# Computing y for two units in one go: a reordering of the mixer's pipeline in a state-space block

## The edit

The y matmuls of two units (both halves of one pair of heads) stand together in quarter 13 + 4j; the transposes of these two stand in quarters 9 + 4j and 10 + 4j, the gating in 14 + 4j and 15 + 4j. A third slot each of the decays, of x and of the gate goes with it (the slots of x and gate are the buffers of B and C, free by then), and a second PSUM bank for y. Decay and dt tables by token go through DRAM, written once in the prologue and read once per group, in place of three VectorE copies per group. In VectorE's order the mask of B times C and the adds of the group before move ahead of the gather, and the adds are spread over other quarters.

```diff
+def pair_at(t, offset):
+    for late in (0, 1):
+        x = t - offset + late * QUARTERS
+        if x >= 0 and x % 4 == 0 and x // 4 < J:
+            return late, x // 4
+    return None
+
+def member_at(t, first):
+    for n in (0, 1):
+        at = pair_at(t, first + n)
+        if at:
+            return at[0], 2 * at[1] + n
+    return None
+
+ADD_QUARTERS = [11, 12, 13, 15, 17, 19, 20, 23]
...
-        dec = sb("dec", [P, 2, 4, 3, P])
+        dec = sb("dec", [P, 3, 4, 3, P])
...
-        y_bank = ps[:, BANK_Y, :]
+        def y_bank(u):
+            return ps[:, BANK_Y if u % 2 == 0 else BANK_BC if u < UNITS - 1 else BANK_X, :]
+        def dec_slot(g, u):
+            return (g * UNITS + u) % 3
+        def x_tokens(j, lo, hi):
+            return bs[:, lo:hi] if j % 3 == 2 else xs[:, j % 3, lo:hi]
+        def z_tokens(j, lo, hi):
+            return cs[:, lo:hi] if j % 3 == 2 else zs[:, j % 3, lo:hi]
+        c_g, dt_g, d0_g = tok_g[:, 0:TT, :], tok_g[:, TT:2 * TT, :], tok_g[:, 2 * TT:TOK, :]
...
+                def load_tables(g):
+                    wait(sp, s_exp, g * 2 * UNITS)
+                    wait(sp, s_xdt, g * UNITS)
+                    sp.dma_start(tok_g[:, :, :].rearrange("p a h -> p (a h)"), tables[g]).then_inc(s_tab, 16)
...
-                def y_of(g, u):
-                    if u == 0:
-                        pe.wait_ge(s_xdt, g * UNITS + 1)
-                    wait(pe, s_g, g * UNITS + u)
-                    for b in range(2):
-                        pe.wait_ge(s_m, g * 2 * UNITS + 2 * u + b + 1)
...
+                def y_of(g, j):
+                    pe.wait_ge(s_xdt, g * UNITS + 2 * j + 2)
+                    if j == 0:
+                        wait(pe, s_mean, g)
+                    wait(pe, s_g, g * UNITS + 2 * j)
+                    pe.wait_ge(s_m, 2 * (g * UNITS + 2 * j + 2))
+                    for u in (2 * j, 2 * j + 1):
...
-                        at = unit_at(t, 11)
+                        at = pair_at(t, 13)
                         if at and (late if at[0] else new):
                             y_of(g - at[0], at[1])
-                        at = unit_at(t, 8)
+                        at = member_at(t, 9)
                         if at and (late if at[0] else new):
                             transpose_x(g - at[0], at[1])
...
-                        at = unit_at(t, 12)
+                        at = member_at(t, 14)
                         if at and (late if at[0] else new):
                             gated(g - at[0], at[1])
...
-                        at = unit_at(t, 9)
+                        at = member_at(t, 14)
+                        if at and (late if at[0] else new):
+                            gate_y(g - at[0], at[1])
+                        at = member_at(t, 10)
                         if at and (late if at[0] else new):
                             times_dt(g - at[0], at[1])
-                        at = unit_at(t, 12)
-                        if at and (late if at[0] else new):
-                            gate_y(g - at[0], at[1])
...
-                            if t == 5:
-                                slices(g)
...
+                        if new and 5 <= t < 9:
+                            mask_b_c(g, t - 5)
+                        if new and late and t in ADD_QUARTERS:
+                            add_group(g - 1, ADD_QUARTERS.index(t))
                         at = out_at(t, new)
                         if at and (late if at[0] else new):
                             gather(g - at[0], at[1], last=not new)
-                        if new and 5 <= t < 9:
-                            mask_b_c(g, t - 5)
...
-                        if new and late and 17 <= t < 25:
-                            add_group(g - 1, t - 17)
...
-                            if t == 15 + 8 * p - (QUARTERS if p == 3 else 0) and (late if p == 3 else new):
+                            if t == (16 + 8 * p) % QUARTERS and (late if p == 3 else new):
                                 split_out(g - (p == 3), p)
```

More of the change, by code:

```diff
@@ L62 @@
 CONVS = 4 + UNITS
+TOK = 2 * TT + B
 OPS = 8 * J // 2
@@ L114, in wait, with build @@
         eng.wait_ge(sem, value)
-def build(nc, x, w_in, w_out, w_gate, w_up, w_down, decays, out):
+def build(nc, x, w_in, w_out, w_gate, w_up, w_down, decays, tables, out):
     with ExitStack() as whole:
@@ L129, in build @@
         acc = keep("acc", [P, TT, HID])
-        c_tok = keep("c_tok", [P, TT, H])
-        dt_tok = keep("dt_tok", [P, TT, H])
-        d0_tok = keep("d0_tok", [P, B, H])
         mask = keep("mask", [P, P])
@@ L144, in build, with prologue @@
         s_wlo = sem("s_wlo")
[L145 to L152, removed]
+        prologue(nc, ps, xn_hi, xn_lo, acc, mask, ident, ones1, w_raw, w_hi, w_lo, par,
+                 s_wraw, s_whi, s_wlo, x, w_in, w_gate, w_up, w_down, decays, tables)
+        mixer(nc, ps, xn_hi, xn_lo, acc, mask, ident, ones1, w_raw, w_hi, w_lo, par,
+              s_wraw, s_whi, s_wlo, w_in, w_out, decays, tables, out)
+def prologue(nc, ps, xn_hi, xn_lo, acc, mask, ident, ones1, w_raw, w_hi, w_lo, par,
+             s_wraw, s_whi, s_wlo, x, w_in, w_gate, w_up, w_down, decays, tables):
     with ExitStack() as ctx:
@@ L177, in prologue @@
         ones = sb("ones", [P, P])
+        tok = sb("tok", [P, G, TOK, HG])
         dtp = sb("dtp", [P, EXTRA])
@@ L216, in prologue @@
         s_decays = sem("p_decays")
+        s_tables = sem("p_tables")
         s_gp = sem("p_gp")
@@ L268, in _ @@
                 sp.dma_start(decays.rearrange("g j e t -> (g j e) t"), d_e[:, :]).then_inc(s_decays, 16)
+                sp.wait_ge(s_tok, TRANSPOSES)
+                sp.dma_start(tables.rearrange("g p a -> p g a"), tok[:, :, :, :].rearrange("p g a h -> p g (a h)")
+                             ).then_inc(s_tables, 16)
                 sp.wait_ge(s_decays, 16)
+                sp.wait_ge(s_tables, 16)
             @block.gpsimd
@@ L477, in _ @@
                         act.wait_ge(s_tr, f + 1)
-                        dst = (c_tok[:, 0:4, :], c_tok[:, 4:8, :], dt_tok[:, 0:4, :], dt_tok[:, 4:8, :],
-                               d0_tok[:, :, :])[f]
-                        act.activation(dst, ps[:, f % 2, :].rearrange("p (a h) -> p a h", a=4),
+                        act.activation(tok[:, :, 4 * f:4 * f + 4, :].rearrange("p g a h -> p a g h"),
+                                       ps[:, f % 2, :].rearrange("p (a g h) -> p a g h", a=4, g=G),
                                        ACT.Copy).then_inc(s_tok, 1)
@@ L645, in _, with mixer @@
                         dt_step(e - 8)
-def mixer(nc, ps, xn_hi, xn_lo, acc, c_tok, dt_tok, d0_tok, mask, ident, ones1, w_raw, w_hi, w_lo, par,
-          s_wraw, s_whi, s_wlo, w_in, w_out, decays, out):
+def mixer(nc, ps, xn_hi, xn_lo, acc, mask, ident, ones1, w_raw, w_hi, w_lo, par,
+          s_wraw, s_whi, s_wlo, w_in, w_out, decays, tables, out):
     with ExitStack() as ctx:
@@ L672, in mixer @@
         c_row = sb("c_row", [P, 2, 2, HT])
-        c_g = sb("c_g", [P, TT, HG])
-        dt_g = sb("dt_g", [P, TT, HG])
-        d0_g = sb("d0_g", [P, B, HG])
+        tok_g = sb("tok_g", [P, TOK, HG])
         mean = sb("mean", [P, TT])
@@ L690, in mixer @@
         s_row = [sem(f"s_row{i}") for i in range(2)]
-        s_slices = sem("s_slices")
+        s_tab = sem("s_tab")
         s_bc = sem("s_bc")
@@ L752, in load_rows @@
                                  ).then_inc(s_row[u % 2], 16)
+                def load_tables(g):
+                    wait(sp, s_exp, g * 2 * UNITS)
+                    wait(sp, s_xdt, g * UNITS)
+                    sp.dma_start(tok_g[:, :, :].rearrange("p a h -> p (a h)"), tables[g]).then_inc(s_tab, 16)
                 def group(g, late):
                     for a in range(TILES):
+                        if a == 6:
+                            load_tables(g)
                         if a >= 6:
@@ L794, in project @@
                     mm.then_inc(s_proj, 1)
-                def y_of(g, u):
-                    if u == 0:
-                        pe.wait_ge(s_xdt, g * UNITS + 1)
-                    wait(pe, s_g, g * UNITS + u)
-                    for b in range(2):
-                        pe.wait_ge(s_m, g * 2 * UNITS + 2 * u + b + 1)
[L804 to L812, removed]
+                def y_of(g, j):
[5 more added lines that the diff above has]
+                    for u in (2 * j, 2 * j + 1):
+                        d = dec_slot(g, u)
+                        for b in range(2):
+                            for e in range(2):
+                                pe.matmul(y_bank(u)[e * HP:(e + 1) * HP, b * S:(b + 1) * S],
+                                          xdt[:, u % 2, 2 * b, e, :],
+                                          dec[:, d, 2 * b + e, 0:2, :], start=True, stop=False)
+                            for e in range(2):
+                                mm = pe.matmul(y_bank(u)[e * HP:(e + 1) * HP, b * S + P:(b + 1) * S],
```

(70 more changed lines are left out.)

## The computation

```python
proj = einsum('bsd,ed->bse', x, in_proj_w)          # gate, (hs, B, C), dt
hBC  = silu(causal_conv(hBC, conv_w) + conv_b)
dt   = clip(softplus(dt + dt_bias), 0, 100)
xch  = hs * dt                                      # x times dt, per head
Y_diag = einsum('bzlhn,bzshn,bhzls,bzshp->bzlhp', C, B, L, xch)
...
y = Y_diag + Y_off + hs * D
g = y * silu(gate)
out = g * rsqrt(mean(g * g, per group) + EPS) * norm_w
return einsum('bsi,oi->bso', out, out_proj_w)
```

## The kernel as it stood

| what | value |
|---|---|
| median of 3 runs | 1656.68 us (1656.33 to 1657.52) |
| profiled execution | 1655.24 us, span 1653.5 us |
| TensorE busy | 1612.9 us, 98% |
| VectorE busy | 1263.3 us, 76% |
| ScalarE busy | 1174.6 us, 71% |
| GpSimd busy | 1068.9 us, 65% |
| y matmuls, 256 columns | 1024 instructions |
| y matmuls, 128 columns | 1024 instructions |
| transposes of x | 512 instructions |

### One profiled run, no edit

One profiled execution on the slowest core, in us unless ns is written; L12 is line 12 of the kernel. 1 busy time (PEld: TensorE's weight loads), 2 busy tenths in 40 slices (PEclk: granted clock), 3 DMA queues, 4 the chain that ended last, 5 costly groups with the idle time before them and its releaser, 6 DMA issues.

```text
span 1653.5 us, 24938 instructions
## 1 busy us (share of the span) xinstructions
PE 1612.9 (98%) x8436; PEld 1251.3 (76%) x8436; DVE 1263.3 (76%) x1801; ACT 1174.6 (71%) x2876; POOL 1068.9 (65%) x686
## 2 busy tenths in 40 slices
PE   7999999999999999999999999999999999999997
PEld 5677877777777777777777777777777877777775
DVE  7962777777877688787878687777878687776876
ACT  5411797858787687858787688858786688858783
POOL 1900387747777477747786577747786577747785
PEclk9999999999999999999999999999999999999999
DMA  7000332223222232223231232223232232222221
GB/s 275 1 26 1 96 97 92 88 65 98 82 91 64 77 101 91 79 65 103 78 103 54 79 100 91 79 68 104 82 95 67 73 97 90 77 71 97 84 83 65
DMA packets 65568, 137.58 MB, mean 83 GB/s; under 512 B 5313, under 2 KB 5313, under 8 KB 65441
## 3 DMA queue, kind: packets, MB, share of 16 engines
q1 hardware_dynamic: 65440, 135.98, 25.7%
HBM read 133.34 MB, written 2.62 MB: 82 GB/s over the span
## 4 chain that ended last, share of the span: by engine, by line
PE 58%; DVE 16%; ACT 7%; POOL 5%; issue 4%; DVEq 0%; ACTq 0%; POOLq 0%
PE ps L791 33%; PE ps L805 5%; PE ps L855 5%; PE ps L854 5%; PE ps L853 4%; DVE acc L1113 3%; DVE wo_lo L1084 3%; DVE cv L1017 3%; PE ps L820 2%; ACT dec L939 2%; PE ps L809 2%; ACT cv L924 1%; POOL g_lo L1190 1%; POOL ssq L1196 1%; POOL dec L1181 1%
## 5 line engine op out<-in xcount | busy, mean ns | idle before, releaser
L1181 POOL TENSOR_TENSOR dec<-dec,cb 128x768 f32<-128x768 f32 x256 | 493.9, 1929 | 254.2 <-ACT dec L949 252.4
L1017 DVE SCALAR_TENSOR_TENSOR cv<-ps,par,cv 128x510 f32<-128x510 f32 (+2 forms) x456 | 340.1, 746 | 144.5 <-ACT cv L924 133.7
L791 PE MATMUL ps<-xn_hi,w_hi 128*128 128x512 f32 x1152 | 340.4, 417 | 1.1 <-PEq L243 1.1
L939 ACT ACTIVATE dec<-c_row,c_g 128x128 f32<-128x128 f32 x1024 | 324.8, 390 | 0.0
L791 PE MATMUL ps<-xn_lo,w_hi 128*128 128x512 f32 x1152 | 316.5, 396 | 0.0
L791 PE MATMUL ps<-xn_hi,w_lo 128*128 128x512 f32 x1152 | 315.7, 396 | 0.0
L1190 POOL TENSOR_TENSOR g_lo<-zs,g_hi 128x512 fp32r<-128x512 f32 x128 | 172.0, 1343 | 158.8 <-ACT g_hi L960 158.7
L791 PEld LDWEIGHTS ps<-xn_hi,w_lo 128*128 128x128 f32 x1152 | 217.4, 189 | 53.2
L791 PEld LDWEIGHTS ps<-xn_lo,w_hi 128*128 128x128 f32 x1152 | 216.9, 188 | 52.6
L791 PEld LDWEIGHTS ps<-xn_hi,w_hi 128*128 128x128 f32 x1152 | 196.1, 189 | 49.3 <-issue 20.9
L1171 POOL TENSOR_TENSOR w_lo<-w_raw,w_hi 128x512 fp32r<-128x512 f32 x143 | 205.7, 1439 | 39.9 <-ACT w_hi L897 39.8
(11 more groups left out here) (142 smaller groups left out, 2404.9 us busy)
## 6 DMA issues: line engine op xcount, KB each, us to landing
c_row<-decays SPq DMA_DIRECT2D x128, 512.0 KB, 3.8
w_raw<-w_in SPq DMA_DIRECT2D x146, 260.0 KB, 2.7
wo_raw<-w_out SPq DMA_DIRECT2D x32, 513.0 KB, 3.7
raw_g<-w_gate SPq DMA_DIRECT2D x4, 688.0 KB, 10.5
raw_u<-w_up SPq DMA_DIRECT2D x4, 688.0 KB, 14.8
raw_d<-w_down SPq DMA_DIRECT2D x3, 768.0 KB, 18.0
acc<-x SPq DMA_DIRECT2D x4, 512.0 KB, 5.5
out<-acc SPq DMA_DIRECT2D x8, 256.0 KB, 2.0
```

What stands on the lines that cost most here:

```text
L791: mm = pe.matmul(ps[:, t % 3, :], w[:, tile % 2, k, :], v[:, k, n * HT:(n + 1) * HT], start=(w is w_hi and v is xn_hi and k == 0), stop=(w ...
L939: down = act.activation(dec[:, u % 2, 2 * b + e, 2 * z, :], c_row[:, u % 2, e, c:c + P], ACT.Relu, bias=c_g[:, t, h:h + 1], scale=-1.0)
L1017: tap = dve.scalar_tensor_tensor(out=cur, in0=taps_view(ps[:, t % 3, :], 0, S - d), scalar=par[:, tile, 3 - d:4 - d], in1=cur, op0=ALU.mul ...
L1181: pool.tensor_tensor(v, v, cb[:, 2 * n + b, :, :].rearrange("p c l -> p (c l)") .unsqueeze(1).to_broadcast([P, 2, 3 * P]), ALU.mult).then_ ...
```

## Expected

TensorE, busy 98% of the span, was taken as the bound. 1656.7 - 23 (fewer switches) - 3 (transposes behind y) - 11 (waits gone) + 6 (late squares, end) gave about 1626 us, range 1614 to 1642.

## Measured

New time over old: 1.0056, so slower.

| | before | after |
|---|---|---|
| median | 1656.51 us (4 runs) | 1665.59 us (4 runs, 1663.62 to 1668.56) |
| ratio | 1 | 1.0056 (95% interval 1.0044 to 1.0068) |
| span of the profiled execution | 1653.5 us | 1661.8 us |

What follows compares the result with a forecast made beforehand.

Steps and rivals of the forecast that it cites:

- the last unit's squares: Counted against the gain: they come a quarter later, close before the sum of squares needs them; shares a 6 us allowance.
- the paired y: With the sum of squares, it now waits for both units of GpSimd's products; could stall some 5 us per group.
- the end: Counted against the gain: at the kernel's end unit 14 waits for unit 15; shares the 6 us allowance.
- slow case: Sum of squares and paired y stall some 5 us in each of 8 groups, eating the gain: about 1663 us.
- the waits of y for VectorE's gating and of B times C for the mask: TensorE waits of 6.1 and 5.0 us should go through more slack behind the gating and an earlier mask: 11 us.
- VectorE busy 76% on average: Engines other than TensorE were put at most 76% busy, with TensorE at 98% as the bound.
- The 26 us for fewer switches between projection and y: TensorE saves 0.36 us at 64 of 128 y blocks, 23 us, plus 3 us from transposes right behind y.
- TensorE's clock was taken as steady: TensorE was taken to run at a granted clock of 0.999; no term for clock falls was given.

## Review

### Why the prediction was wrong

The forecast was 1626 us (1614 to 1642), 30 us less; measured were 1665.59 us, 9 us more than before.

- Main cause: TensorE's second transpose of a pair waits for VectorE to multiply the first by dt, 32.4 us in 17 waits where the kernel before had 1.1 us in one. The changed order puts x times dt behind the taps, an add and the gating of an older unit, and the transposes stand one quarter apart instead of two. With x times dt of the first unit moved ahead of the add and the gating, and nothing else, the kernel took 1628.59 us, 37 us less, which is all but 3 us of what the forecast missed by. Between the two profiled executions the difference was 33.5 us. Counted from one start to the next, where 0.23 us is the undisturbed step, the second transposes start 37.9 us late in all in the changed kernel and 6.0 us with the move: 31.9 of the 33.5 us. Falls of TensorE's clock account for the rest as far as the traces show: two in the later groups are gone, some 3.1 us, while the one in the first group stays and lasts twice as long. Among the executions of the changed kernel, too, the time rises as the mean granted clock falls (1663.6 us at 0.994, 1664.8 and 1666.4 at 0.992, 1668.6 at 0.990).
- The step that failed is the list of what stands against the gain. It named the last unit's squares, the paired y and the end, with 6 us, and a slow case of 5 us in each group at the sum of squares or y. A stall of that kind came, 0.79 + 2.85 us in each later group, but at the transposes, to which the forecast gave nothing. TensorE shows no wait for the squares at all, and y waits for GpSimd's products in the last group alone, 4.8 us in two places. So it is luck that the slow case, 1663 us, lies near the measured time. The prediction followed y's own inputs to their new slack and never asked the same of the transposes, though the diff moves them, their bank's reader and what stands ahead of it.
- The forecast had the waits of y for VectorE's gating and of B times C for the mask go, 11 us: they went. But the same reordering of VectorE (gating first in its quarter, adds and split moved into quarters 13 to 17) made the wait that replaced them. VectorE busy 76% on average said nothing on these quarters: it stood idle 2.90 us for ScalarE in quarter 16 and was then busy almost without a gap until x times dt. With the adds moved behind x times dt the kernel took 1641.12 us, with the split put back 1640.95.
- The 26 us for fewer switches between projection and y were right in size: 0.40 us at a pair that nothing holds up, 64 pairs. They show in the total only when the wait is away: a later group then takes 180.28 us instead of 185.12. Of these 4.84 us less, eight pairs make 3.2 and the waits of y and of B times C that went 1.5.
- The end was allowed for: from the last projected quarter on it takes 4.4 us more. Of this the wait of y for GpSimd's products, now of both units, explains only a part: 4.8 us in two places, where the kernel before had 3.0 us in three; the rest was not taken apart.
- TensorE's clock was taken as steady, as the profile before showed it. Around three of the waits the granted clock went to 1.2 instead of 2.4 GHz for a while, four projection matmuls took 1.91 us instead of 1.10, and one such fall made its group 1.57 us longer. The Trainium skill, "TensorE: Matmul & The Clock Gate", section "What's actually happening", describes these two levels and ties them to how busy the engine has been; the trace agrees in that each fall inside the groups comes with a wait, between 0.4 us before its end and 1.4 us after.

### What to carry to other kernels

When a reordering brings two consumers of one buffer closer together, look up who empties the buffer between them, and list what that engine's program order puts ahead of the emptying in that very quarter; an engine's mean load does not tell. Price the new slack of every instruction that the diff moves, not only of those that the change is about. A gain that shows in undisturbed stretches and not in the total can still be had: find the wait that ate it, and move its releaser, as here.

### What the runs showed of the hardware beyond expectation

The length of a wait did not decide alone whether the clock fell. In the changed kernel the waits of 2.85 us in quarter 18 of the seven later groups left it at full in five and came with a fall in two; with x times dt put ahead of the gating within its quarter, waits of about 2.0 us were followed by a fall in five of seven. Wait and fall together then cost 2.0 + 1.5 us, more than a wait of 2.85 us without one. With the split put back or the adds moved, waits of about 1.1 us came with no fall.

VectorE's add of two SBUF tiles takes 0.75 us by itself but 1.79 us where GpSimd is at work (timelines of VectorE and, last, of GpSimd in the changed kernel):

```profile
773.31 0.75 DVE L1176 SCALAR_TENSOR_TENSOR acc<-acc_g,rg,acc 128x512 f32<-128x512 f32 x1
...
785.13 1.79 DVE L1176 SCALAR_TENSOR_TENSOR acc<-acc_g,rg,acc 128x512 f32<-128x512 f32 x1
...
784.56 1.81 POOL L1223 TENSOR_TENSOR w_lo<-w_raw,w_hi 128x512 fp32r<-128x512 f32 x1
```

The second add ended at 786.92, 0.55 us after GpSimd's instruction, and so did the add in the same place of each later group; the taps, which read PSUM, kept their 0.75 us each beside GpSimd's work. The Trainium skill, "SBUF — State Buffer", section "SBUF: two separate sides", says that VectorE with two SBUF inputs and GpSimd share a port pair that one holds for its whole instruction. The trace agrees: the add's end followed GpSimd's. It goes the other way too: with the split put back, VectorE's second half of it was under way when GpSimd began a multiply, the split kept its time, and the multiply took 2.30 us where it takes 1.84 elsewhere. So where an add or the split stands in VectorE's order also sets how long it takes, 2.60 us or 1.41 for the split.
